# Lookup layer's prelude: four of the eight second key products ahead of the last turns, and the sigmoid table load behind the first two normed inputs

### What is the reference?

```python
def _L1_ffn_ref(inputs, bn_gamma, bn_beta, w_q, keys_p, down, up):
    x = inputs.reshape(b * s, d)
    mean, var = x.mean(axis=0), x.var(axis=0)
    xn = (x - mean) * jax.lax.rsqrt(var + EPS) * bn_gamma + bn_beta
    q = (xn @ w_q.T).reshape(b, s, 2, NH, KD).transpose(2, 0, 1, 3, 4)
    sim = jnp.einsum('pbnhd,hkpd->pbnhk', q, keys_p)
    scores, idx = jax.lax.top_k(sim, K)
    ...
    sc, pk = jax.lax.top_k(all_scores, K)
    wd = down[indices]
    hmid = jax.nn.sigmoid(sc) * jax.nn.gelu(jnp.einsum('bnd,bnhkd->bnhk', inputs, wd), approximate=False)
    return jnp.einsum('bnhk,bnhkd->bnd', hmid, up[indices])
x = x + _L1_ffn_ref(_layernorm(x, axis=-1), ...)
```

### What does the change do?

`key_products` takes a range of heads, and only the call that ends at the eighth head raises the semaphore. Heads 0 to 3 of the second half are issued before the last group's turns, heads 4 to 7 behind them, as the whole half was before. On ScalarE the dummy sigmoid that brings the table in moves from ahead of the wait for the batch norm to behind the first two normed inputs.

```diff
-    def key_products(pe, p):
-
-        for h in range(PK_HEADS):
+    def key_products(pe, p, lo, hi):
+
+        for h in range(lo, hi):
             c = (2 * h + p) * NK
             last = pe.matmul(bank[4][:, c:c + NK], WKQ[:, p * PK_HEADS + h, :], keysT[:, c:c + NK],
                              start=True, stop=True)
-        last.then_inc(ak_done, 1)
+        if hi == PK_HEADS:
+            last.then_inc(ak_done, 1)
 
     def tensor1(pe, A):
         weights_in(pe, A)
-        key_products(pe, 0)
+        key_products(pe, 0, 0, PK_HEADS)
+        key_products(pe, 1, 0, 4)
         norm_tensor(pe, A)
-        key_products(pe, 1)
+        key_products(pe, 1, 4, PK_HEADS)
@@
         lowered(0, 0, 0)
-        act.activation(scratch[:, 3:4], gamma[:], ACT.Sigmoid)
         act.wait_ge(bn_ready, 1)
         inputs(0, 0, 0)
         inputs(1, 1, 1)
+        act.activation(scratch[:, 3:4], gamma[:], ACT.Sigmoid)
         copy_sims(0, 0, 0)
         inputs(2, 2, 2)
         steps1(act, step)
```

### Where does the old version spend its time?

The page is one execution under the profiler, slowest core; times in us unless marked ns, Lnnn a source line. Parts: engine busy times, 40 slices in busy tenths (PEclk is TensorE's granted clock), DMA queues, the critical chain, the costliest instruction groups (busy, mean ns, idle before and its releaser), DMA issues.

```text
span 1523.8 us, 30477 instructions
## 1 busy us (share of the span) xinstructions
PE 1381.9 (91%) x9625; PEld 948.1 (62%) x9625; DVE 1018.4 (67%) x3557; ACT 905.1 (59%) x1883; POOL 680.1 (45%) x936
## 2 busy tenths in 40 slices
PE   5999889999999778788878888999899999998998
PEld 2454457777777577777754555444467777776565
DVE  5667377777776699999965555533576666666466
ACT  3666456666666478787746666433376666664422
POOL 4442045555554399999954330000164444442300
PEclk9999999999999799999999999899999999999999
DMA  2007000000000000000000000000000000000000
GB/s 67 19 19 280 31 5 5 3 3 3 3 3 2 28 1 1 2 0 0 2 1 1 1 2 2 28 1 0 4 5 4 3 3 3 3 1 1 1 14 14
DMA packets 12667, 21.79 MB, mean 14 GB/s; under 512 B 3088, under 2 KB 9120, under 8 KB 11936
## 3 DMA queue, kind: packets, MB, share of 16 engines
q1 hardware_dynamic: 12576, 20.63, 3.9%
HBM read 19.58 MB, written 1.05 MB: 14 GB/s over the span
## 4 chain that ended last, share of the span: by engine, by line
PE 68%; DVE 12%; ACT 8%; issue 7%; POOL 4%; DVEq 0%; DMA 0%; ACTq 0%; POOLq 0%; SPq 0%
PE bank L998 8%; PE bank L1033 7%; PE bank L1011 6%; PE bank L964 4%; POOL sb_KM L1936 4%; PE bank L985 4%; PE bank L2043 4%; PE bank L2289 3%; PE bank L965 3%; DVE sb_both L2010 3%; PE bank L977 3%; PE bank L428 3%; PE bank L485 2%; ACT sb_KM L645 2%; PE bank L2382 2%
## 5 line engine op out<-in xcount | busy, mean ns | idle before, releaser
L1293 POOL TENSOR_TENSOR sb_both<-sb_both,sb_winv 128x512 f32<-128x512 f32 x256 | 260.9, 1040 | 454.3 <-DVE sb_winv L1212 454.3
L1102 ACT ACTIVATE sb_both<-sb_both,sb_wneg 128x256 f32<-128x256 f32 x512 | 253.1, 495 | 125.9 <-DVE sb_wneg L1206 125.9
L1936 POOL TENSOR_TENSOR sb_KM<-sb_OT 128x1024 f32<-128x1024 f32 x128 | 240.1, 1913 | 18.2 <-ACT sb_OT L1886 9.6
L1206 DVE CUSTOM_DVE_ANT_0 sb_both<-bank,sb_pen 128x256 f32<-128x256 f32 x512 | 182.0, 420 | 0.0
L1824 PE MATMUL bank<-sb_ident,sb_both 128*128 128x128 f32 x1024 | 136.7, 283 | 49.0 <-DVE sb_both L2010 26.7
L2010 DVE SCALAR_TENSOR_TENSOR sb_both<-sb_KM,sb_best,bank 128x1024 f32<-128x1024 f32 x128 | 158.8, 1274 | 13.9 <-ACT bank L1904 13.7
L1904 ACT ACTIVATE bank<-sb_KM 128x1024 f32<-128x1024 f32 x128 | 130.0, 1024 | 50.1 <-DVE sb_both L2010 30.8
L1824 PEld LDWEIGHTS bank<-sb_ident,sb_both 128*128 128x128 f32 x1024 | 117.4, 146 | 63.8 <-DVE sb_both L2010 37.7
L1011 PE MATMUL bank<-sb_ident,sb_both 128*128 128x128 f32 x1024 | 134.1, 273 | 8.6 <-DVE sb_QT L1219 5.8
L1011 PEld LDWEIGHTS bank<-sb_ident,sb_both 128*128 128x128 f32 x1024 | 118.4, 141 | 27.1 <-issue 12.6
L998 PE MATMUL bank<-sb_KM 64*128 64x256 f32 x1024 | 127.8, 389 | 0.0
(11 more groups left out here) (293 smaller groups left out, 2712.8 us busy)
## 6 DMA issues: line engine op xcount, KB each, us to landing
sb_ctxT_in<-in_ctxT SPq DMA_DIRECT2D x24, 128.0 KB, 2.3
sb_F<-in_F SPq DMA_DIRECT2D x2, 1024.0 KB
sb_XO<-in_ctx SPq DMA_DIRECT2D x8, 128.0 KB, 2.0
sb_WKQ<-in_WKQ SPq DMA_DIRECT2D x1, 1024.0 KB, 8.9
sb_W1ALL<-in_ctxT SPq DMA_DIRECT2D x1, 1024.0 KB, 4.7
sb_xn_all<-in_keymask SPq DMA_DIRECT2D x1, 1024.0 KB, 4.7
out_x<-sb_x SPq DMA_DIRECT2D x4, 256.0 KB, 2.3
sb_x<-in_x SPq DMA_DIRECT2D x1, 896.0 KB, 4.9
```

What stands on the lines that cost most here:

```text
L1102: last = act.activation(p, p, ACT.Exp, scale=-1.0, bias=wneg[:, t % 4, h, i:i + 1], accum_out=wsum[:, t % 4, h, i:i + 1])
L1206: dve.tensor_tensor_reduce(PRW[:, t % 4, h, i, :], s[:, h, i, :], mask, -1.0, BIG, ALU.add, ALU.min, wneg[:, t % 4, h, i:i + 1]).then_inc( ...
L1293: pool.tensor_tensor(p, p, winv[:, t % 4, :, i:i + 1].broadcast_to([P, 2, SEQ]), ALU.mult).then_inc(w_norm, 1)
L1936: pool.tensor_tensor(dst, s[:, h, 0, :].unsqueeze(2).broadcast_to([P, NK, NK]), s[:, h, 1, :].unsqueeze(1).broadcast_to([P, NK, NK]), ALU. ...
```

### What were the times without the change?

| what | us |
|---|---|
| median of 3 runs (lowest, highest) | 1522.06 (1519.95, 1525.79) |
| span of the profiled execution | 1523.8 |
| L1936, GpSimd pair sums, 128 of them: busy, idle just before them | 240.1, 18.2 |
| first pair sum (L1936) starts, from the span's start | 525.40 |
| TensorE busy over the whole span | 1381.9 (91%) |

### What was predicted before the run?

The prediction took the TensorE-to-ScalarE chain to bound the loop's start and GpSimd's pair sums the loop. Key products 1.73 us plus table load 1.35 us gave 3.1 us saved; forecast 1518.8 us, range 1515.5 to 1522.0.

### Did it help?

The edit hardly moved the run time (-0.42%).

| | kernel before | kernel after |
|---|---|---|
| median, 10 executions each | 1522.64 us | 1516.79 us |
| lowest to highest | 1519.95 to 1525.84 | 1512.11 to 1520.22 |
| span of the profiled execution | 1523.8 | 1510.2 |
| addition of the last attention batch (L1190) starts | 507.32 | 502.54 |
| first pair sum (L1936, after: L1938) starts | 525.40 | 516.44 |

The ratio is 0.9958, 95% interval 0.9941 to 0.9975: in this comparison the kernel after was faster, by 2.5 to 5.9 thousandths.

The account below looks back on a forecast made before the run.

Parts of the forecast that it names:

- the clock as a side chance: Lookup prelude: clock holds through the shortened idle time, lower products (3.76 us) halve, gain stops at 3.9 us; three in ten.
- The sum of 3.1 us: Chain ahead of the lookup loop: 1.73 us from key products plus 1.35 us from the table load.
- Clock: this step: TensorE's idle stretch before the turns: clock fell there (mean 0.75); the sum keeps half clock behind it.
- Key products, 1.73 us: Behind the turns, eight took 3.46 us at half clock; moving four into TensorE's idle stretch saves 1.73 us.
- Table load, 1.35 us: ScalarE before the first normed input: load and dummy, 1.42 us minus a small gap, move into the wait for similarities.
- a rival that came about in part: ScalarE, lookup prelude: table load lands before the first similarities' copy and delays it; no separate chance given.
- The rival's price: Table reload or delayed copy: two loads of 1.28 us leave about 1522.5 us, 1524 with a disturbed clock in the loop.
- The cap, 3.9 us: First normed input: if the clock holds, the batch norm at 518.0 ends last and the gain stops at 3.9 us.
- No loss later: Lookup loop, led by GpSimd's pair sums: they begin earlier by what the prelude saves, and the gain should stay whole.
- No further table load: ScalarE's moved inputs: the strongest opposing case had them need another table reload; two loads of 1.28 us, about 1522.5 us.

### Why was the prediction right, and where a step of it was wrong?

The prediction was 1518.8 us, a gain of 3.3 us, with the clock as a side chance. Measured were 1516.79 us and a gain of 5.85 us; the direction, the range and "within 0.5%" held. The sum of 3.1 us was worked out for a chain on which TensorE still ends last; in neither trace of the kernel after did it. That the number came near all the same is in part luck: the cap that took its place lies near it, at 3.9 us by the prediction and 4.2 by the first pair of traces.

**The main cause of the measured outcome**, as far as the traces show it, is that TensorE's share of the prelude (the stretch from the last attention addition to the first pair sum of the lookup loop) no longer ends last. Before, the turns, the second half's products and the lower products took 7.9 us at half clock. The turns and the window over all three in the kernel before (the third figure from the end is the granted clock, 0.50):

```profile
512.02 1.12 PE L1607 MATMUL bank<-sb_ident,sb_xn_all 128*128 128x128 f32 x4 [1.71 <-DVE sb_xn_all L1584]
...
512.02:519.96 7.94, 7.94 (x36) 7.64 (x36) 6.71 (x29) 1.79 (x3) 3.72 (x2) 0.50 0.00 0
```

With four key products in the idle time ahead of them, what is left took 3.3 us at full clock (507.23 to 510.56) in the first trace, and 5.0 us in the second, where the clock fell under the lower products. In both ScalarE waits for VectorE's batch norm instead, 1.85 and 0.23 us. The prelude went from 18.08 to 13.90 us, and in a second pair of traces from 18.07 to 13.48. That is 4.2 to 4.6 us, 0.27 to 0.30%. The rest of the measured 5.85 us isn't explained by the prelude; see the last part of this section.

**Clock: this step was wrong.** The sum rests on the clock still falling in the idle stretch, so that what stays behind it runs at half; the prediction gave three chances in ten that the clock would last over the shortened idle time. In all four traces with the early products (two of the whole change, one with the key products alone, one with all eight repeated behind the turns) the clock read 1.00 over the last 0.9 us ahead of the turns and through them. Of four traces with the idle time left at 1.7 us, it fell within it in three (0.75, 0.90 and 0.79 on average there), and in one, with the table load moved alone, it fell only in the products behind. That is four of four against one of four, so it is well supported but rests on few traces. Each half of the key products' move, filling the gap and shortening the work behind it, gives a good part of the gain by itself. The kernel that fills the gap and computes all eight products again behind the turns, so that no work leaves the path, had its first normed input 3.78 us earlier (prelude 13.86 us). The kernel that leaves the four products out altogether, so that the gap stays empty, had it 3.27 us earlier (prelude 14.38). The whole change had it 4.19 us earlier. The first two are single traces. All have the table load moved, which by itself is worth 1.5 us of it where TensorE ends last; and the two gains don't add, since the batch norm caps them.

**Key products, 1.73 us: right at half clock, and too small with the clock kept.** It was half of the 3.46 us that eight products took at half clock, and with the four products left out and the clock fallen the lower products did begin 1.72 us earlier. With the clock kept the second batch of products took 0.98 us, and the lower products 2.03 instead of 3.76.

**Table load, 1.35 us: not a term of its own.** The prediction added it to the key products' term. With the key products moved and the load left in place the prelude was 13.90 us, the same as with both, and ScalarE idled 0.33 us behind the load. At the first input the load's move paid 1.5 us where TensorE was late (moved alone, the prelude was 2.80 us shorter, 15.28 us, of which a later fall of the clock gave 1.28) and nothing where it wasn't. The two terms of the sum were set side by side, but both draw on the same slack; what caps them together is the batch norm.

**The load in its new place: a rival that came about in part.** The prediction named the danger that the load delays the copy of the first similarities, and counted nothing for it. Load and dummy end 2.39 us behind the start of the first input. The similarities end 2.67 us behind it at half clock, so the load is hidden (first trace of the kernel after), but 1.74 us behind it at full clock, and then the copy comes about 0.5 us late. That happened in the second trace of the kernel after, with all eight products repeated, and with the four products left out. The rival's price doesn't follow from its rows: 3.1 us saved less two loads of 1.28 us leaves 0.5 us, or about 1521.5 us and not 1522.5. No second load was seen.

**The cap, 3.9 us: right in kind.** The first input came 4.19 us earlier. The last turned group was copied 0.47 us earlier as the turns ran at full clock, which let the batch norm end 0.22 us earlier too, and the input then follows it by 0.04 us.

**No loss later: right in the first pair of traces.** From the first to the last pair sum 246.8 us before and 246.9 after. In the second pair the kernel before took 250.1 us for the same loop and the kernel after 246.9. The kernel before had three waits of 1.57 to 1.72 us before a pair sum there, where about 0.55 us is usual, and each comes some 4 us behind a stretch of 6.5 us with the clock at half for most of it (0.54 over 640.5 to 647.0 us, ahead of the pair sum at 651.2). That the clock is the reason is likely from this order, but wasn't tested.

No further table load was needed for the moved inputs: with the Gelu table in, the first normed inputs (L1879) start without one. This agrees with the Trainium skill, "ScalarE: Activation LUTs", section "Table sets: the hidden batching unit", by which identity and copy are part of every table set.

**What the prediction couldn't see: the time beyond 4.2 us.** The first comparison's 5.85 us weren't found again: the second series gave a ratio of 0.9992. By their means the two series differ by 7.0 and 1.8 us (standard errors 1.1 and 0.7), more than the scatter within them explains. All timed executions together have a mean of 1517.76 us for the kernel after (20) and 1521.56 us for the kernel before (58); these 3.8 us lie near the prelude's gain, but with two series so far apart that is no proof of it. The traces, cut at the last attention addition and at the first and last pair sum (us):

| kernel | to the addition | prelude | loop | behind it | whole span | first L485 at |
|---|---|---|---|---|---|---|
| before | 507.3 | 18.08 | 246.8 | 751.6 | 1523.8 | 34.7 |
| before, second trace | 507.1 | 18.07 | 250.1 | 746.9 | 1522.1 | 34.4 |
| table load moved alone | 503.1 | 15.28 | 247.8 | 749.0 | 1515.2 | 33.1 |
| after | 502.5 | 13.90 | 246.9 | 746.9 | 1510.2 | 30.0 |
| after, second trace | 501.4 | 13.48 | 246.9 | 751.6 | 1513.3 | 31.3 |
| key products moved alone | 502.5 | 13.90 | 246.8 | 752.6 | 1515.8 | 30.0 |
| all eight repeated | 502.5 | 13.86 | 246.9 | 749.0 | 1512.2 | 30.0 |
| four left out | 502.6 | 14.38 | 246.8 | 748.8 | 1512.6 | 30.0 |

Behind the loop the same kernel takes 746.9 us in one trace and 751.6 in the other, before as well as after, so these 4.7 us aren't the change's. Ahead of the prelude it is less clear. The first attention layer differs within one kernel (eight matmul records at 15.8 us took 1.14 us in the first trace of the kernel after and 2.09 in the second), but all five traces of kernels with the edited TensorE program reached the first product of the next step (L485) at 30.0 to 31.3 us, and all three with the old one at 33.1 to 34.7. Whether that is chance or comes with the edited program stays open; a lasting gain of 4 us there on top of the prelude's would not fit the second series, whose interval ends at 3.2 us. The traced executions aren't typical either: both of the kernel after were the fastest of their ten (1512.11 and 1515.32 us, medians 1516.79 and 1519.92).

One stretch behind the loop, in the last feed-forward layer's prelude, shows the clock at work. The kernel before:

```profile
1388.00:1425.00 37.00, 32.44 (x187) 22.64 (x188) 21.77 (x126) 15.36 (x26) 9.83 (x18) 0.86 0.00 1
```

The kernel before, second trace:

```profile
1388.00:1425.00 37.00, 31.85 (x201) 22.64 (x200) 23.14 (x127) 17.18 (x30) 11.46 (x20) 0.95 0.00 1
```

The kernel after:

```profile
1388.00:1425.00 37.00, 34.80 (x190) 23.62 (x189) 15.73 (x89) 16.50 (x28) 15.25 (x12) 0.95 0.00 1
```

The kernel after, second trace:

```profile
1388.00:1425.00 37.00, 34.86 (x189) 24.56 (x188) 14.09 (x88) 16.00 (x28) 13.60 (x11) 0.86 0.00 1
```

The last figures but two are the granted clock: 0.86 and 0.95 for the same kernel before, 0.95 and 0.86 for the same kernel after. So within one kernel it changes from one execution to the next, whatever the change does. (Between the kernels the windows don't hold quite the same work, as the kernel after is some 10 us ahead.) 4.2 us are a ratio of 0.9972: it lies within the first comparison's interval (0.9941 to 0.9975), just outside the second's (0.9979 to 1.0005), and within that of the key products alone (0.9988, 0.9967 to 1.0008). So the timed runs don't show the size of the prelude's gain, the second series taken alone speaks for less, and whether the unprofiled executions had the same preludes stays open. How often the load's move pays, that is how often TensorE is late, against how often the load delays the copy, isn't settled by these few traces.

### What carries over to other kernels?

A gap of TensorE is a place for small independent work, and its worth can be more than the work's own time: price what follows the gap at both clock levels (a wait that hides a table load at half clock may be too short for it at full clock), and look for the engine that ends last once TensorE is early. Don't add up two savings on one chain before checking them against that next engine: here the table load's 1.4 us overlapped with what the key products gave, and was worth nothing on top of it in the trace where both could be told apart. For a change of 0.3% in a kernel whose executions spread over 8 us, measure the stretch between two landmarks in the traces: two series of ten executions of this same kernel had medians of 1516.79 and 1519.92 us.

### What did the runs show of the hardware?

The point at which the clock falls isn't fixed by the program. With TensorE's program the same up to there, it fell inside the idle 1.7 us in both traces of the kernel before and with the four products left out, and behind it, in the products at full work, with the table load moved alone. In the kernel that repeats the products it fell under the lower products, after 0.81 us of idle time and about 2.5 us of full work at 1.00 (it reads 1.00 over 509.30 to 509.60 and 0.60 over the next 0.3 us), and was back at full for the similarities (1.00 from 514.0 on). The kernel after did both: in its first trace the clock lasted until TensorE had been idle again, in its second it fell under the lower products. A later fall in one place can cost in another: with the clock lost under the lower products the similarities ran at full (1.10 us), with it kept they ran at half (2.04 us), and the preludes are 13.48 and 13.90 us.

The Trainium skill, "TensorE: Matmul & The Clock Gate", section "What's actually happening", says that the activity monitor's window runs freely and isn't reset by a kernel's start, so that the same kernel sees different transition points. The two traces of the kernel after agree with the second part: in one the eight matmul records at 15.8 us of the first attention layer took 1.14 us, in the other 2.09, and the first L485 came at 30.0 and at 31.3 us.
